# Cross-attention scores in three fp32r passes from split queries and keys, first loads in parts, and final gates in plain fp32 with rows on the partitions

**Profile.** The page is one execution under the profiler, slowest core; times in us unless marked ns, Lnnn a source line. Parts: engine busy times, 40 slices in busy tenths (PEclk is TensorE's granted clock), DMA queues, the critical chain, the costliest instruction groups (busy, mean ns, idle before and its releaser), DMA issues.

```text
span 531.7 us, 12540 instructions; the slowest of 8 cores (526.3 to 531.7 us)
## 1 busy us (share of the span) xinstructions
PE 504.2 (95%) x4260; PEld 437.6 (82%) x4260; DVE 391.2 (74%) x779; ACT 341.2 (64%) x895; POOL 138.3 (26%) x193
## 2 busy tenths in 40 slices
PE   2899999999999999999999999999999999999983
PEld 2698987778997877889998987989998888889873
DVE  2748887896757858997748768877759678686666
ACT  3469558776478668775459478784649478774421
POOL 0104104122314354221334234334130320031140
PEclk9899999999999999999999999999999999999987
DMA  8442421143543223243522323421522131121000
GB/s 214 150 160 82 145 81 41 39 148 108 141 145 112 82 79 107 93 146 106 157 84 80 104 84 88 159 86 41 184 81 81 41 116 61 41 80 59 28 0 18
DMA packets 14909, 51.18 MB, mean 96 GB/s; under 512 B 1808, under 2 KB 2032, under 8 KB 14848
## 3 DMA queue, kind: packets, MB, share of 16 engines
q1 hardware_dynamic: 13168, 45.98, 28.4%
q10 hardware_dynamic: 1680, 4.41, 2.5%
HBM read 50.16 MB, written 0.23 MB: 95 GB/s over the span
## 4 chain that ended last, share of the span: by engine, by line
PE 84%; DVE 5%; ACT 4%; issue 3%; DMA 2%; SPq 0%; DVEq 0%; POOLq 0%; ACTq 0%
PE ps L570 11%; PE ps L556 9%; PE ps L737 9%; PE ps L558 8%; PE ps L557 8%; PE ps L761 8%; PE ps L597 6%; PE ps L598 5%; PE ps L603 5%; ACT probs L852 4%; DMA event_rows<-rows 2%; PE ps L683 2%; PE ps L577 2%; PE ps L576 2%; PE ps L585 2%
## 5 line engine op out<-in xcount | busy, mean ns | idle before, releaser
L532 POOL TENSOR_TENSOR w_low<-stage,w_high 128x256 fp32r<-128x256 f32 x132 | 96.2, 761 | 232.3 <-ACT w_high L843 231.0
L852 ACT ACTIVATE probs<-ps,minus_max 112x112 f32<-112x112 f32 (+1 forms) x258 | 116.0, 498 | 28.0 <-DVE minus_max L1073 22.9
L843 ACT ACTIVATE w_high<-stage 128x1024 fp32r<-128x1024 f32 x80 | 85.4, 1073 | 24.8 <-DMA stage<-weights 16.7
L1073 DVE TENSOR_REDUCE minus_max<-ps 112x2 f32<-112x750 f32 x64 | 58.3, 932 | 20.4 <-PE ps L737 20.4
L1009 DVE TENSOR_TENSOR w_low<-stage,w_high 128x1024 fp32r<-128x1024 f32 x47 | 59.0, 1257 | 13.5 <-ACT w_high L843 13.4
L570 PE MATMUL ps<-ident,probs 112*125 112x112 f32 (+1 forms) x518 | 63.6, 271 | 2.5 <-DVE probs L1091 0.7
L570 PEld LDWEIGHTS ps<-ident,probs 112*125 112x125 f32 (+1 forms) x518 | 59.6, 175 | 7.2 <-issue 5.8
L597 PE MATMUL ps<-hT_high,w_high 128*128 128x224 f32 x256 | 64.5, 277 | 0.5 <-issue 0.5
L598 PE MATMUL ps<-hT_high,w_low 128*128 128x224 f32 x256 | 63.8, 275 | 0.0
L852 ACT ACTIVATION_READ_ACCUMULATOR probs<-ps,minus_max 112x1 f32 x258 | 61.2, 240 | 0.0
L519 POOL TENSOR_TENSOR rstd<-var_eps,minus_half 112x1 f32<-112x1 f32 x30 | 20.7, 690 | 146.2 <-DVE var_eps L993 146.1
(11 more groups left out here) (130 smaller groups left out, 1076.1 us busy)
## 6 DMA issues: line engine op xcount, KB each, us to landing
stage<-weights SPq DMA_DIRECT2D x80, 512.0 KB, 4.0
event_rows<-rows ACTq DMA_DIRECT2D x11, 336.0 KB, 4.0
probs<-weights SPq DMA_DIRECT2D x4, 512.0 KB, 8.4
values<-ctx_t SPq DMA_DIRECT2D x2, 376.0 KB, 5.7
event_rows<-rows SPq DMA_DIRECT2D x2, 336.0 KB, 12.4
event_rows<-rows ACTq DMA_DIRECT2D x1, 384.0 KB, 3.6
X<-x SPq DMA_DIRECT2D x1, 224.0 KB, 10.9
values<-rows ACTq DMA_DIRECT2D x1, 224.0 KB, 3.1
```

The source lines that it names most:

```text
L532: last = nc.gpsimd.tensor_tensor(WL[:, slot_of(n), cc], stages[stage_of(n)][:, cc], WH[:, slot_of(n), cc].bitcast(F32), ALU.subtract)
L843: return nc.scalar.activation(o, i, ACT.Copy)
L852: last = nc.scalar.activation(p, s, ACT.Exp, bias=least, scale=scale, accum_out=total)
```

**Starting point.**

- median of 3 runs (range): 533.33 us (532.89 to 533.44)
- the profiled execution: its time, span of its slowest core: 534.28 us, 531.7 us
- busy in that span: PE, PEld, DVE, ACT, POOL: 504.2, 437.6, 391.2, 341.2, 138.3 us
- PE busy by stretch: 0 to 10, 10 to 20, 20 to 30 us: 0.15, 8.08, 10.00 us
- 85 to 122 us (cross-attention of the first layer): PE, DVE, ACT busy: 36.34, 30.21, 29.05 us of 37
- 500 to 515 and 515 to 532 us: PE busy: 11.74 of 15, 8.44 of 17 us
- POOL (GpSimd) busy, 85 to 122 us: 7.90 us

**Reference program.**

```python
for i in range(4):
    h = _ln(x, ln1_g[i], ln1_b[i])
    q, k, v = jnp.split(h @ w_qkv[i], 3, axis=-1)
    x = _mha(_heads(q), _heads(k), _heads(v)) @ w_sa_o[i] + b_sa_o[i] + x
    h = _ln(x, ln2_g[i], ln2_b[i])
    q = h @ w_q[i]
    k, v = jnp.split(context @ w_kv[i], 2, axis=-1)
    x = _mha(_heads(q), _heads(k), _heads(v)) @ w_ca_o[i] + b_ca_o[i] + x
    h = _ln(x, ln3_g[i], ln3_b[i])
    x = gelu(h @ w_ff1[i] + b_ff1[i]) @ w_ff2[i] + b_ff2[i] + x
tok = context @ W_proj + b_proj
routed = softmax(x @ tok.T / 16) @ tok
ps_n, in_n = _ln(x, g_state, beta_state), _ln(routed, g_input, beta_input)
u = sigmoid(concat(ps_n, in_n) @ W_u + b_u)
r = sigmoid(concat(ps_n, in_n) @ W_r + b_r)
cand = tanh(concat(r * ps_n, in_n) @ W_n + b_n)
return _ln((1 - u) * x + u * cand, g_out, beta_out)
```

**Modification.** Queries and keys of cross-attention are kept as a high and a low part, and the scores are three fp32r products. The key ring has 4 places instead of 5, and the weights 10 slots instead of 12. The first context and weight loads are cut in parts, the duplicate rows are no longer loaded, the first row vector comes as one row and is spread by a product with ones, and TensorE does 30 transposes before its first job. The final gates multiply unsplit fp32 blocks, straight from the staging buffers; u and the candidate have rows on the partitions, with their biases added by a product with the identity, and the transposes of the new state go. All job lists are new.

```diff
-SLOTS = 12
+SLOTS = 10
-K_RING, P_RING = 5, 5
+K_RING, P_RING = 4, 5
...
             pe.wait_ge(consts_set, 3)
+            for _ in range(WARM_UPS):
+                turn(ps[:, 7, 0:128], ident[:, :], 128)
...
                 elif kind == "s":
...
-                    for a in range(2):
-                        rows, ks = slice(64 * a, 64 * a + 64), (l * 2 * HP + p) % K_RING
-                        last = nc.tensor.matmul(ps[0:T, bank + a, 0:S], qT[rows, h2, b * T:(b + 1) * T], KX[rows, ks, 0:S],
-                                                start=True, stop=True)
+                    ks = (l * 2 * HP + p) % K_RING
+                    for n, (q, k) in enumerate(((QXh, KXh), (QXh, KXl), (QXl, KXh))):
+                        for a in range(2):
+                            rows = slice(64 * a, 64 * a + 64)
+                            last = nc.tensor.matmul(ps[0:T, bank + a, 0:SP], q[rows, h2, b * T:(b + 1) * T], k[rows, ks, :],
+                                                    start=n == 0, stop=n == 2)
...
-                    copy(KX[:, (l * 2 * HP + hp) % K_RING, :], o[:, 0:SP]).then_inc(freeing(job), 1)
+                    copy(KXh[:, (l * 2 * HP + hp) % K_RING, :], o[:, 0:SP]).then_inc(k_high, 1)
...
                 elif kind == "q":
                     j = job[2]
-                    dve.wait_ge(ready[kind], PE_NTH[job])
-                    nc.vector.tensor_scalar(qT[:, 2 * j:2 * j + 2, :].rearrange("p a t -> p (a t)"), o[:, 0:2 * T2], -SCALE,
-                                            None, ALU.mult).then_inc(freeing(job), 1)
+                    dve.wait_ge(q_high, ACT_NTH[job])
+                    high, low = (a[:, 2 * j:2 * j + 2, :].rearrange("p a t -> p (a t)") for a in (QXh, QXl))
+                    nc.vector.scalar_tensor_tensor(low, o[:, 0:2 * T2], -SCALE, high.bitcast(F32), ALU.mult, ALU.subtract) \
+                        .then_inc(freeing(job), 1)
                 elif kind == "k":
                     _, l, hp = job
-                    dve.wait_ge(ready[kind], PE_NTH[job])
-                    nc.vector.tensor_copy(KX[:, (l * 2 * HP + hp) % K_RING, :], o[:, 0:SP]).then_inc(freeing(job), 1)
+                    dve.wait_ge(k_high, ACT_NTH[job])
+                    ks = (l * 2 * HP + hp) % K_RING
+                    nc.vector.tensor_tensor(KXl[:, ks, :], o[:, 0:SP], KXh[:, ks, :].bitcast(F32), ALU.subtract) \
+                        .then_inc(freeing(job), 1)
...
-                    step(nc.vector.scalar_tensor_tensor(rp[:, m, :], rT[:, m, :], 1.0, hh[:, m, :], ALU.add, ALU.mult))
-                    step(nc.vector.tensor_copy(rph[:, m, :], rp[:, m, :]))
-                    nc.vector.tensor_tensor(rpl[:, m, :], rp[:, m, :], rph[:, m, :].bitcast(F32), ALU.subtract) \
-                        .then_inc(rp_split, 1)
+                    nc.vector.scalar_tensor_tensor(rp[:, m, :], rT[:, m, :], 1.0, hh[:, m, :], ALU.add, ALU.mult) \
+                        .then_inc(rp_made, 1)
```

More of the change, by code:

```diff
@@ L245, in holder_of @@
         return "ot", job[1], SA, job[2]
-    if job[0] in ("gs", "ta"):
+    if job[0] in ("gs", "gi", "ta"):
         return ("gs",) + job[1:3]
@@ L249, in holder_of @@
         return "gs", "n", job[1]
+    if job == FIRST_V:
+        return ("va",) + job[1:]
     return job
@@ L288 @@
 W_AT = {job[1:]: n for n, job in enumerate(WEIGHTS)}
+LAST_BLOCK = ("w", L, "l1_r", 0)
 def stage_of(n):
@@ L419, in xattn_program @@
-    xkept, nsT, rp, hh = kT[:, 0:2, :], kT[:, 2:4, :], kT[:, 4:6, :], kT[:, 6:8, :]
-    inTh, inTl, rph, rpl = Gh[:, 0:2, :], Gl[:, 0:2, :], Gh[:, 2:4, :], Gl[:, 2:4, :]
+    BU, BN = GO[:, ROW_OUT, :], RI[:, ROW_OUT, :]
+    qrow, krow = (a[:, :, :].rearrange("p f t -> p (f t)") for a in (qT, kT))
+    xT, rT = qT[:, 0:2, :], qT[:, 2:4, :]
+    u2 = qrow[0:T, 4 * T2:4 * T2 + 2 * D].rearrange("p (b d) -> p b d", b=2)
+    cand = krow[0:T, 0:2 * D].rearrange("p (b d) -> p b d", b=2)
+    rp, hh = kT[:, 4:6, :], kT[:, 6:8, :]
@@ L422, in xattn_program @@
+    hT = P[:, 4, 2 * T2:4 * T2].rearrange("p (k t) -> p k t", k=2)
+    inT = P[:, 4, 0:2 * T2].rearrange("p (k t) -> p k t", k=2)
+    gate_block = {"l1_r": free[:, 2 * D:2 * D + BLK]}
+    gate_block.update((k, stages[stage_of(W_AT[L, k, 0])]) for k in ("l1_u", "l1_n"))
     ps = es.enter_context(nc.psum_tensor("ps", [128, 8, 512], F32))
     consts_set = sem("consts_set")
-    x_in, ctx_in, cols_loaded, rows_loaded = sem("x_in"), sems("ctx_in"), sem("cols_loaded"), sems("rows_loaded")
+    x_in, ctx_in, cols_loaded, rows_loaded = sem("x_in"), sems("ctx_in", 2 * B), sem("cols_loaded"), sems("rows_loaded")
@@ L465, in await_freed, with await_out_row @@
         eng.wait_ge(freed[bank], use)
+    def await_out_row(eng, e):
+        if e == 0:
+            await_freed(eng, ("row", 1))
+        else:
+            await_rows(eng, e)
     def await_rows(eng, e):
-        eng.wait_ge(rows_loaded[e % 2], 16 * (e // 2 + 1))
+        if e == 0:
+            await_freed(eng, ("row", 0))
+        else:
+            eng.wait_ge(rows_loaded[e % 2], 16 * ((e + 1) // 2))
     def load_rows(eng, e):
@@ L488, in _ @@
                 elif kind == "ctx":
-                    b = job[1]
-                    sp.dma_start(craw[b].rearrange("p a s -> p (a s)"), ctx_t[b]).then_inc(ctx_in[b], 16)
+                    _, b, a = job
+                    n = CL if a else 128
+                    sp.dma_start(craw[b][0:n, a, :], ctx_t[b][0:n, a * SP:(a + 1) * SP]).then_inc(ctx_in[2 * b + a], 16)
+                elif kind == "wa":
+                    sp.dma_start(stages[0][:, 0:HALF], weights[0][:, 0:HALF]).then_inc(main_in[0], 16)
                 elif kind == "w":
@@ L497, in _ @@
                         sp.wait_ge(w_split[stage_of(n)], stage_use(n) - 1)
-                    sp.dma_start(stages[stage_of(n)], weights[n]).then_inc(stage_in[stage_of(n)], 16)
-                elif kind == "rows":
-                    load_rows(sp, job[1])
+                    if n >= SINGLE:
+                        sp.dma_start(stages[stage_of(n)], weights[n]).then_inc(stage_in[stage_of(n)], 16)
+                        continue
+                    if n > 0:
+                        sp.dma_start(stages[n][:, 0:HALF], weights[n][:, 0:HALF]).then_inc(main_in[n], 16)
+                    sp.dma_start(stages[n][0:CL, HALF:BLK], weights[n][0:CL, HALF:BLK]).then_inc(stage_in[n], 16)
+                elif kind == "rows":
+                    e = job[1]
+                    if e == 0:
+                        sp.dma_start(first_row, rows_in[0:1, :]).then_inc(row_in, 16)
+                    else:
+                        if e == 1:
+                            sp.wait_ge(ready["row"], PE_NTH["row", 1])
+                        load_rows(sp, e)
                 elif kind == "store":
@@ L514, in _ @@
                                     base=0, pattern=[[-1, 128]], channel_multiplier=1).then_inc(consts_set, 1)
+            pool.wait_ge(consts_set, 3)
+            nc.gpsimd.memset(ones[:, :], 1.0).then_inc(consts_set, 1)
+            for n in range(SINGLE):
+                pool.wait_ge(consts_set, 4 + n)
+                nc.gpsimd.memset(WL[CL:128, slot_of(n), HALF:BLK].bitcast(F32), 0.0).then_inc(consts_set, 1)
+            pool.wait_ge(consts_set, 4 + SINGLE)
             def power(at, var, value, done):
@@ L547, in _ @@
                 elif kind == "out":
-                    power(job[1], out_var, DVE_NTH["yt", job[1]], out_rstd)
+                    power(job[1], out_var, DVE_NTH["fs", job[1]], out_rstd)
         @block.tensor
@@ L577, in by_context_columns, with main_rows, rest_rows @@
                 return nc.tensor.matmul(o, rl, CT[:, b, 2, :], start=False, stop=True)
-            def by_context_rows(o, main, rest, b, t):
+            def main_rows(o, main, b, t):
                 tt = slice(t * KC, (t + 1) * KC)
-                (mh, ml), (rh, rl) = main, rest
-                three(o, CT[:, b, 0, tt], CT[:, b, 1, tt], mh, ml, True, False)
+                return three(o, CT[:, b, 0, tt], CT[:, b, 1, tt], *main, True, False)
+            def rest_rows(o, rest, b, t):
+                tt = slice(t * KC, (t + 1) * KC)
+                rh, rl = rest
                 nc.tensor.matmul(o, CT[:, b, 2, tt], rh, start=False, stop=False)
@@ L604, in from_normed, with gate_ready, gate_columns, gate_rows @@
                 return last
-            def gate(o, which, m, hs, ls, rows, start, stop):
-                wh, wl = wblock(which)
+            def gate_ready(which):
+                if which == "l1_r":
+                    pe.wait_ge(gate_in, 16)
+                else:
+                    n = W_AT[L, which, 0]
+                    pe.wait_ge(stage_in[stage_of(n)], 16 * stage_use(n))
+            def gate_columns(o, which, m, src, rows):
                 for k in range(2):
                     c0 = (rows + k) * D + m * 128
-                    last = three(o, wh[:, c0:c0 + 128], wl[:, c0:c0 + 128], hs[:, k, :], ls[:, k, :],
```

(204 more changed lines are left out.)

131 lines of the change are left out of this document (65 added, 66 removed), and 281 rows, old and new, of tables (ACT_WORDS, DVE_WORDS, PE_WORDS, POOL_WORDS).

**Estimate beforehand.** The prediction took TensorE to bound the kernel and summed 533.3 - 12 (scores after waits) - 4 (start) - 4 (end) = 513 us, expecting 504 to 524 us.

**Effect.** About level: a run takes 0.3% more time than it did.

| | before | changed |
|---|---|---|
| median of 6 runs each (range) | 533.38 us (532.89 to 534.66) | 535.07 us (533.94 to 536.13) |
| ratio to before, 95% interval | | 1.003 (1.0015 to 1.0044) |
| profiled execution, span of its slowest core | 531.7 us | 533.5 us |

In some executions (551.6 to 552.7 us for the kernel before) two to four cores ran at a lower granted clock, 0.93 to 0.94; all medians and ratios here leave such executions out.

The account below looks back on a forecast made before the run.

Parts of the forecast that it names:

- TensorE bounds the kernel: Whole kernel: TensorE busy 504.2 of 531.7 us, so TensorE time removed leaves the total if VectorE and ScalarE can follow.
- The two heads still overlap: Cross-attention scores: if both heads' fp32r products run at once, three passes take about 0.5 us a job.
- the strongest way to the other side: Cross-attention scores: fp32r products on 64 rows do not overlap, 16 us more, kernel about 541 us; slower given 0.09.
- 64 jobs save 16 us: Cross-attention scores: a job falls from 0.76 us to about 0.5 us, saving 16 us over 64 jobs.
- A quarter of the gain goes in new waits: Cross-attention: key and query blocks pass both ScalarE and VectorE; waits take a quarter of the score gain, 12 us remain.
- The start gives 4 us: Kernel start: thirty transposes and smaller first loads remove half the matmul slowness and part of the idle 10 us: 4 us.
- The end gives 4 us net: Final gates: no splitting steps or last transposes, but costlier fp32 products: 4 us net gain.
- the sum: Whole kernel: 533.3 less 12 (scores), 4 (start) and 4 (end) gives 513 us.

**Why the prediction was wrong.**

**Main cause.** The new job lists. They cost more than the three-pass scores, the transposes at the start and the new end give back. With the plain fp32 score product, the 12 weight slots and the five key places of before put back, and without low parts, the changed kernel still took 540.3 us (ratio to before 1.010). In the three layer periods between the first cross-attention score and that of the fourth layer, that kernel and the kernel before run the same code for each job, but for one more column in the score products; only the lists differ. It took 366.95 us for them against 361.0, with TensorE idle for 9.7 us against 3.95, while TensorE was busy for 357.3 us on core 0 in both. The load of the other engines is not the reason: leaving out the subtractions on VectorE left 10.1 us of idle time, and moving the copies off ScalarE 9.9 us, and the waits view names no DMA in these periods on core 0. The three passes put into the kernel before, without low parts, took 529.5 us against 533.6 (ratio 0.989), so under the old lists they do gain. The lists also make TensorE's own work longer: the same 64 plain score jobs took 48.4 us of it in 30 groups and 50.7 us in 40 (core 7). No run put the old lists under the whole of the new code.

**"TensorE bounds the kernel."** Right in the main: it was idle for 10.6 of 364.6 us in the three periods. Taking the passes out of the changed kernel cost 7.7 us, or 6.3 us where the subtractions were gone as well.

**"The two heads still overlap."** Right; the strongest way to the other side, six products one after another, did not happen. Both heads start together and the passes follow at 0.17 us. The Trainium skill, "TensorEngine Tiling (Array Packing)", section Key Properties, says that different tiles run matmuls in parallel; the trace agrees.

**"64 jobs save 16 us": mis-sized.** This is the first step that failed. It set 0.76 us, the mean of before with what entering and leaving a score job costs, against 0.5 us for three bare passes. Like against like, a job that stands alone went from 0.82 us to 0.69 to 0.71 us, and a further job behind it from 0.63 us (two took 1.45 us) to 0.51 us: 0.12 us a job, 8 us over 64. TensorE's time in the scores fell by 5.6 us under the old lists (48.4 to 42.7 us) and by 6.7 us under the new ones (50.7 to 44.0 us), but only by 4.3 us from the kernel before to the changed one, as the new list splits them into more groups. In the kernel's time the passes were worth 7.7 and 6.3 us by taking them out, and 4 to 6 us by putting them into the kernel before. The first pass behind another kind of job lasts 0.42 instead of 0.33 us. The Trainium skill, "TensorEngine Tiling (Array Packing)", section Key Properties, says that a change of tiling mode drains TensorE. The trace does not show that this is the reason: a product on 128 rows behind transposes on 112 rows also lasted 0.42 instead of 0.33 us (changed kernel, core 0, 18.75 us).

**"A quarter of the gain goes in new waits" on VectorE and ScalarE.** Too much, and in the wrong place. Leaving the subtractions out gained 0.9 us (534.2 against 535.1 us), not 4. VectorE's 36 us more of work mostly fell into its idle time.

**"The start gives 4 us."** The transposes are worth about that: without them the kernel took 3.8 us more (3.1 us by the ratios to the kernel before). The start as a whole gives nothing. The first cross-attention score came at 68.95 us against 68.05 in the kernel before; without the transposes it came at 73.3 us, although the first product started at 8.0 us on core 0 instead of 11.3. What uses this up: 1.2 and 0.5 us of waits on softmax and its copies on core 0, where the kernel before had none, 1.5 us for the products that spread the first row, and a value and a query product that stood further back before.

**"The end gives 4 us net."** The number came out, in part by luck: from the first routed score on it took 26.1 us, before 29.95. On core 0 it was 4.3 us less, and only 1.7 us of this (16.4 against 18.1 us) lie behind the transposes of the routed rows, the stretch that the step priced. The other 2.6 us (9.8 against 12.4 us) lie ahead of them; about 0.9 us there are a transpose of x and a bias product that were placed ahead of the routed score.

**What the sum left out.** It held nothing for the job lists, as if work taken off a busy TensorE left the total wherever the order had been rewritten. With the plain score product, the slots and the ring of before, the changed kernel was 6.7 us slower than the kernel before, and it had about 4 us from the transposes at the start and 3.9 us from the end in hand: 14 to 15 us are lost elsewhere. Of these, 6.0 us lie in the three full periods (366.95 against 361.0), nearly all of it idle time of TensorE. Another 2.8 us lie between the fourth score and the routed score (72.3 against 69.5), where TensorE is not idle: scores and transposes in more groups, 0.9 us each, and jobs moved there. The rest lies ahead of the first score.

**What stays open.** Why the new lists leave TensorE idle at these places. One link can be read in the code but was not tried: a key product may stand only behind the score that frees its place in the ring, so with four places key product 4 of the third layer (`k.2.4`) cannot stand before that layer's first score (`s.2.0`). Putting five places back did not test this, as the lists stayed those written for four. The old list has `k.2.3 k.2.4` and `v.2.1.4` inside the self-attention softmax of the third layer, the new one only `k.2.3`; on core 0 TensorE idled there for 0.2 us before and for 2.8 us changed (0.85 + 0.44 + 0.66 + 0.86). Moving two value products to just ahead of the transposes of the normalized rows brought nothing (536.1 us): the waits went on to the next step of the chain, so a list may have too few free jobs in a stretch, not only wrong places. What the new start and the first layer lose was not told apart.

**What to carry to other kernels.**

When a change rewrites the order of the work, price the order by itself: list what fills TensorE in each dependent chain (softmax, normalization) before and after, ask whether smaller rings or fewer buffers forbid a filler, and count into how many groups the short jobs fall. Compare the time of a short job like with like, entering cost included on both sides. A change of several parts is best measured part by part: here the scores alone in the old kernel gave about 1%, which the whole gave away.

**What the runs showed of the hardware.**

- Plain fp32 against three fp32r passes, 64 rows, 112 x 376, two heads at once: 0.63 us against 0.51 us a job, back to back. The advantage is a fifth, not a third. A job that stands alone costs 0.19 us more in both forms (0.82 and 0.70 us).
- Thirty transposes of 128 columns from 1.9 us on moved the first real matmuls from 0.43 to 0.23 us apart. On core 4 TensorE fell back to 0.43 us between 13.7 and 16.7 us. It had been idle for 0.7 us at 7.7 us and for 0.5 us at 9.9 us; core 0 of the same execution had been idle for 1.6 us at 7.2 us and did not fall back, so these gaps do not settle why. For 512 columns the two spacings are close to those of the clock's two levels, 1.2 and 2.4 GHz (427 and 213 ns).
- The Trainium skill, "TensorE: Matmul & The Clock Gate", section What's actually happening, says that the slow state is the default and activity ends it; the run without the transposes agrees, with 0.43 us until 17.3 us. The granted clock of the rows does not show all of it: in the kernel before it was 0.97 over 10 to 20 us, with most of the matmuls there 0.43 us apart.
